# Spectral mixing per frequency in a two-layer convolution kernel: phased weights, signed identities and four small transfers in place of tap weights

## The chip, the cores and the metric

The kernel runs on one NeuronCore of one Trainium2 chip. The metric is the device time of one launch in microseconds (us), smaller is better; the table below gives the median of three runs. A second source of numbers is one execution recorded by the hardware profiler: when each engine's instruction began, how long it took, and what it waited for.

Engine names in the rows: PE is TensorE (matmuls), PEld its weight loads, DVE is VectorE, ACT is ScalarE, POOL is GpSimd, SP is SyncE, which here only issues DMA transfers (SPq).

## The reference, cut to what matters

An input x of 16 images with 64 channels of 128 x 128 pixels passes through two residual layers. Both begin with a group normalisation over pairs of channels. The first adds a 3 x 3 convolution whose taps are equal along the last axis, and a low-pass spectral product in 16 x 16 frequencies; the second is a Winograd-like convolution in 10 x 10 tiles with per-frequency complex weights.

```python
def _L0_conv_ref(x, conv_w, conv_b, bias):
    w2d = broadcast(conv_w[..., None])                 # 3 taps, repeated along the last axis
    conv_out = conv(x, w2d, padding=1) + conv_b
    x_fft = fftn(x, axes=(2, 3))[..., :16, :16]
    k_fft = fftn(pad(w2d), axes=(2, 3))[..., :16, :16]
    out_fft = einsum('bcxy,kcxy->bkxy', x_fft, k_fft)  # the product that the change rewrites
    return real(ifftn(out_fft, s=(H, W))) + conv_out + bias

def _L1_conv_ref(x, weight_re, weight_im):
    tiles = 10 x 10 windows of padded x, step 8        # 256 tiles of an image
    Xre, Xim = t2d(tiles)
    Yre, Yim = complex product over channels with (weight_re, weight_im), each frequency by itself
    return middle 8 x 8 of inverse t2d(Yre, Yim)

x = x + _L0_conv_ref(_gn(x), ...)
x = x + _L1_conv_ref(_gn(x), ...)
```

## The kernel before, in words

All 16 images run one after the other, two buffers deep (`U = 2`). The work is software-pipelined by hand: while an image is in its second layer, the first layer's spectrum of the next image is made in its gaps. Each engine has its own program, written in the order in which it runs, with semaphores between them; `upto(it, u, n, k)` is the semaphore value after k events of image (it, u). Nothing reorders it, so an instruction that waits holds everything behind it on its engine.

One repetition (one image) of PE's program, in `image` of the tensor block:

1. `convolve`: the 3 x 3 convolution of this image (L964, L970, L980), and between its steps the row DFT of the next image (`rows_dft`, L883, transposed in L896). Behind it stand six filler matmuls, `keep_busy` (L870), which multiply the identity by itself.
2. The statistics of the convolved image. DVE adds the last convolution rows, runs BATCH_NORM_STATS (L501) and aggregates them (L507); PE's first `mean` (L864, a matmul with one column) averages over the group; DVE takes the spread (L513 to L515), PE's second `mean` averages that; then DVE and ACT make the scale (L520 to L531) and the three engines DVE, ACT and POOL write the normalised image `xn` in bands (L585, L751, L445, then the long bands L452 on POOL). Between and behind the two means PE runs the 16 column-DFT matmuls of the next image (`columns_dft`, L904, 128 x 128 stationary, 32 columns), cut 2, 4 and 10, and three more fillers.
3. `pixels_and_spectra`, group 0: DVE gathers windows of 8 tiles (`gather`, L602, SBUF to SBUF), PE transposes them (L1025), ACT copies out (L773), PE transforms (L1038), DVE and ACT copy the result to `spec` (L621, L786). Then the products of group 0 (`products`, L1057), and the same for group 1.
4. `transpose`, group 0: 16 fills of one PSUM bank each (L1082). Each fill goes through ACT (L812, the fp16 high part), then DVE (L633, the fp16 low part, which needs the high part); four banks, so fill n needs L633 of fill n - 4. After fills 3, 6, 9 and 12 (`MIXED_AFTER`) PE issues one `mix` matmul of the next image (L914, 384 columns: all taps of all frequencies at once), and ACT copies it out (`mixed`, L737). Before its first fill ACT scales the spectrum (`spectrum_normalised`, L731, L733). Behind the last fill stands `sum_taps` (L920, six matmuls of 256 columns).
5. `products`, group 1, with the inverse transforms of group 0 between (L1109). PE's product fill 3 waits for DVE's `summed` (L557, L558), since both use the PSUM bank `wide[3]`. DVE's order there is: the 16 L633, `summed`, four box sums of the next image (L552, in turns with POOL's L420, L421), then the results (L643), of which result 0 releases PE's inverse 2.
6. `transpose`, group 1, then `rows_inverse` (L930) of the next image, which needs `z_t`, then the rest of the inverses and `coefficients` (L948).

SP's queue, in order, for each image: x rows for the row DFT (`rows_of_channels`, L312), stores of the image two back (L321), more rows, the image halves (L328), then 33 transfers of row pairs (`row_pairs`, L345), the later ones each behind a wait for a product fill of group 1.

At the start, before the first repetition, the same steps run for image 0 with nothing beside them: spectrum, mix, sum, `rows_inverse`. POOL meanwhile adds the two weight tensors (L482, four instructions).

## Time and profile before

| | |
|---|---|
| median of 3 runs | 2569.69 us |
| lowest and highest | 2559.27 and 2576.85 us |
| the profiled execution | 2587.95 us |
| span of its trace | 2586.2 us |
| PE, DVE, ACT, POOL busy | 93%, 70%, 49%, 28% |
| mean granted TensorE clock | 0.968 of full speed |

The profiled execution is 18.3 us above the median, and 1.75 us longer than its span. A row of the timeline gives start, duration, engine, line, operation, output<-input, shapes, a count of merged instructions, and in brackets the idle time before and its releaser. A matmul of fp32 data counts as two records (x2), a transpose or an fp16 matmul as one. A row of busy time by stretch gives start:end and length, then the busy time and instructions of PE, PEld, DVE, ACT and POOL, then the mean granted TensorE clock, the DMA share and GB/s.

### The profile page before, as it was taken

How to read it: one execution, taken by the hardware profiler on the slowest of the kernel's cores; microseconds unless marked ns; L12 is line 12 of the kernel's file. 1: busy time of each engine (PE TensorE's matmuls, PEld its weight loads, DVE VectorE, ACT ScalarE, POOL GpSimd, SP SyncE). 2: the span in 40 equal slices, each digit the busy share in tenths (PEclk: the TensorE clock that was granted, in tenths of full speed). 3: DMA queues.
4: the chain of work that ended last, by engine and by line, in shares of the span. 5: the costliest groups of instructions: out<-in, count | busy, mean ns of one | idle time of the engine just before them, and what ended most of it. 6: DMA issues, size and time to landing. Idle time of an engine off the chain costs nothing.

```text
span 2586.2 us, 65632 instructions
## 1 busy us (share of the span) xinstructions
PE 2413.6 (93%) x27876; PEld 1959.3 (76%) x27876; DVE 1812.4 (70%) x3219; ACT 1262.4 (49%) x2194; POOL 718.0 (28%) x984
## 2 busy tenths in 40 slices
PE   1799999999999999999999999999999999999987
PEld 1488695978869688695977869688695978869686
DVE  2377676777758677576777768677776876758755
ACT  1256354554636446364554636456354654636444
POOL 3515123141420415113151330415123141420410
PEclk8799999999999999999999999999999999999989
DMA  9504517063450714518063360714427062360402
GB/s 262 177 13 125 138 52 211 14 185 65 112 151 18 207 40 115 148 35 218 12 176 87 86 177 14 220 30 135 128 58 205 14 184 66 107 156 14 119 1 66
DMA packets 221702, 280.79 MB, mean 109 GB/s; under 512 B 15588, under 2 KB 212708, under 8 KB 212964
## 3 DMA queue, kind: packets, MB, share of 16 engines
q1 hardware_dynamic: 219680, 275.05, 39.5%
q8 instruction: 222, 3.64, 0.6%
q10 hardware_dynamic: 1732, 1.54, 0.2%
q14 instruction: 68, 0.56, 0.1%
HBM read 209.42 MB, written 67.11 MB: 107 GB/s over the span
## 4 chain that ended last, share of the span: by engine, by line
PE 78%; DVE 13%; issue 3%; ACT 3%; SPq 2%; POOL 0%; DMA 0%; DVEq 0%; POOLq 0%; ACTq 0%
PE pw L1057 14%; PE pw L1038 14%; PE ps L964 9%; PE ps L1109 7%; PE ps L1025 7%; DVE u L633 6%; PE ps L970 5%; PE ps L1082 4%; DVE s_x L621 4%; PE ps L980 3%; PE pw L883 3%; PE pw L948 2%; PE pw L904 2%; PE pw L920 2%; PE pw L870 1%
## 5 line engine op out<-in xcount | busy, mean ns | idle before, releaser
L420 POOL TENSOR_TENSOR pairs<-s_x 128x504 f32<-128x504 f32 (+1 forms) x272 | 278.1, 1023 | 1045.4 <-DMA s_x<-in_x_dram 835.8
L1038 PE MATMUL pw<-fwd,xp 100*128 100x100 f32 x4096 | 544.7, 278 | 11.3 <-DVE s_x L621 5.5
L1038 PEld LDWEIGHTS pw<-fwd,xp 100*128 100x128 f32 x4096 | 510.4, 196 | 22.8 <-DVE s_x L621 9.5
L621 DVE COPY s_x<-pw 64x400 f32<-64x400 f32 x768 | 439.9, 573 | 124.7 <-PE pw L1038 115.9
L773 ACT COPY xp<-ps 100x512 f32<-100x512 f32 x512 | 297.7, 585 | 286.5 <-PE ps L1025 285.5
L1057 PE MATMUL pw<-wf,s_x 128*128 128x128 f32 x3200 | 394.9, 279 | 8.6 <-issue 8.6
L1057 PEld LDWEIGHTS pw<-wf,s_x 128*128 128x128 f32 x3200 | 371.1, 192 | 12.0 <-issue 11.2
L801 ACT COPY u<-pw 128x512 f32<-128x512 f32 (+1 forms) x416 | 235.2, 569 | 281.3 <-PE pw L1057 281.3
L633 DVE TENSOR_TENSOR u<-ps,u 100x512 f16<-100x512 f32 x512 | 313.3, 682 | 47.3 <-ACT u L812 44.5
L1025 PE MATMUL ps<-ident,s_x 128*100 128x128 f32 x2048 | 321.5, 284 | 15.0 <-DVE s_x L602 14.7
L501 DVE BATCH_NORM_STATS2 st<-xr 128x6 f32<-128x512 f32 x512 | 318.3, 682 | 22.7 <-DMA xr<-in_x_dram 17.9
L572 DVE TENSOR_TENSOR xr<-ps,xr 128x512 f32<-128x512 f32 x256 | 164.7, 685 | 235.9 <-PE ps L980 235.9
L1082 PE MATMUL ps<-ident,u 128*100 128x128 f32 x2048 | 278.5, 278 | 12.9 <-ACT u L801 7.4
L812 ACT CAST u<-ps 100x512 f16<-100x512 f32 x512 | 278.9, 594 | 14.0 <-PE ps L1082 11.7
L1082 PEld LDWEIGHTS ps<-ident,u 128*100 128x100 f32 x2048 | 214.4, 128 | 88.3 <-DVE u L633 63.1
L1025 PEld LDWEIGHTS ps<-ident,s_x 128*100 128x100 f32 x2048 | 248.6, 141 | 19.2 <-issue 17.5
L964 PE MATMUL ps<-s_x,ws 128*64 128x512 f32 x1024 | 245.4, 597 | 0.7 <-DVE xr L572 0.7
L643 DVE TENSOR_TENSOR xr<-ps,xr 128x512 f32<-128x512 f32 x256 | 172.6, 689 | 102.7 <-PE ps L1109 101.4
L708 ACT COPY u<-pw 128x512 f32<-128x512 f32 x64 | 37.5, 586 | 402.6 <-PE pw L883 402.6
L1109 PE MATMUL ps<-inv,u 100*128 100x64 f16 x6144 | 210.8, 194 | 15.2 <-DVE u L633 11.9
L1109 PEld LDWEIGHTS ps<-inv,u 100*128 100x128 f16 x6144 | 203.4, 99 | 25.0 <-DVE u L633 18.1
L602 DVE COPY s_x<-u 128x800 f32<-128x800 f32 x256 | 171.7, 676 | 65.5 <-POOL u L452 29.1
(83 smaller groups left out, 2389.5 us busy)
## 6 DMA issues: line engine op xcount, KB each, us to landing
xr<-in_x_dram SPq DMA_DIRECT2D x64, 1024.0 KB, 16.5
out_dram<-xr SPq DMA_DIRECT2D x64, 1024.0 KB, 10.3
s_x<-in_x_dram SPq DMA_DIRECT2D x496, 128.0 KB, 3.0
xp<-in_x_dram SPq DMA_DIRECT2D x128, 256.0 KB, 5.2
u<-in_x_dram SPq DMA_DIRECT2D x128, 256.0 KB, 5.0
wf<-in_p_w_dram SPq DMA_DIRECT2D x1, 3200.0 KB, 11.6
xr<-in_q_w_dram SPq DMA_DIRECT2D x1, 3200.0 KB, 18.7
s_x<-in_x_dram SPq DMA_DIRECT2D x16, 96.0 KB, 2.5
```

What stands on the lines that cost most here:

```text
L420: pool.tensor_tensor(two[:, :, 1:W - 1], dst[:, :, 0:W - 2], dst[:, :, 2:W], ALU.add).then_inc(pool_step, 1)
L501: return dve.bn_stats(st[:, m, :], x1[:, 4 * m:4 * m + 4, :].rearrange("p r w -> p (r w)"))
L621: ins = dve.tensor_copy(dst, src[:, v])
L633: dve.tensor_tensor(low, ps[(n + 2) % 4][0:PX, :].rearrange("p (o h t) -> p t h o", o=4, h=2), high, ALU.subtract).then_inc(t2_low, 1)
L773: act.copy(px[n % 2][0:PX, :], ps[2 + n % 2][0:PX, :]).then_inc(t1_done, 1)
L812: act.copy(qt[0][0:PX, :, :, 4 * n:4 * n + 4], ps[(n + 2) % 4][0:PX, :].rearrange("p (o h t) -> p t h o", o=4, h=2)).then_inc(t2_high, 1)
L964: pe.matmul(banks[par][C * h:C * h + C, :], ws[:, C * par:C * par + C], s[:, r:r + 4, :].rearrange("p r w -> p (r w)"), start=True, stop=F ...
L1025: ins = pe.transpose(ps[2 + n % 2][0:PX, P * j:P * j + P], tile, ident[:, :])
L1038: ins = pe.matmul(pw[(m // 2) % 2][:, m % 2, PX * j:PX * j + PX], px[m % 2][0:PX, P * j:P * j + P], fwd[0:PX, :], start=True, stop=True)
L1057: ins = pe.matmul(wide[n % 4][:, P * j:P * j + P], spec[:, 4 * n + j, :], wf[:, 4 * n + j, :], start=True, stop=True)
L1082: ins = pe.transpose(ps[(n + 2) % 4][0:PX, P * j:P * j + P], yt[:, 4 * n + j, :], ident[:, :])
L1109: ins = pe.matmul(ps[n % banks][:, KEPT * j:KEPT * j + KEPT], qt[v][0:PX, t, :, :].rearrange("p h o -> p (h o)"), inv[0:PX, KEPT * w:KEPT ...
```

## The change

The spectral product is computed in another way, and the means move.

- **Columns.** The column DFT now writes real and imaginary parts in separate blocks of 16 (`dft` is regrouped). It stays 16 matmuls, all behind the second mean. The first mean stands directly behind the row DFT; between the means stand four fillers; the six fillers in front and the three behind are gone.
- **Complex product.** After fill 3, `combine`: eight fp32 matmuls (128 rows, 64 output partitions, 256 columns) with the identity or the negated identity add real and imaginary parts. ACT then scales them out of PSUM (`spectrum_normalised`, now here).
- **Mixing per row frequency.** After fill 9, `mix`: 16 matmuls, each with a 128 x 32 stationary operand and 64 columns, into four column groups. Their weights `wk` (tap weights times phases, summed over taps) are made once by POOL at the start, in five instructions of 128 x 1024. L914, L737 and L920 are gone, and the constants for them (768 and 384 columns) are no longer loaded.
- **Moving the result.** DVE copies the sum out in four copies of 32 x 256 and adds the bias; four DMAs (`by_column_rank`) move it to the layout that `rows_inverse` reads. They stand on SP's queue behind the row pairs, and on ACT's queue at the start. `rows_inverse` and the next rows for the row DFT wait for them.

```diff
-            def mixed(it, u, q):
-                act.wait_ge(y_full, upto(it, u, 4, q + 1))
-                act.copy(y_t[:, q, :], wide[q][:, 0:2 * K0 * C]).then_inc(y_done, 1)
...
             def summed(it, u):
                 dve.wait_ge(z_full, upto(it, u, 1, 1))
-                link(dve.tensor_copy(z_t, wide[3][:, 0:4 * C]))
-                dve.tensor_tensor(z_t[0:1, 0:C], z_t[0:1, 0:C], brow[:, :], ALU.add).then_inc(z_done, 1)
+                for cg in range(3, -1, -1):
+                    ins = dve.tensor_copy(z_raw[:, cg:TRUNC:4, :],
+                                          wide[3][2 * TRUNC * cg:2 * TRUNC * cg + 2 * TRUNC, 0:4 * C].rearrange("p (f o) -> p f o", o=C))
+                link(ins)
+                dve.tensor_tensor(z_raw[0:1, 0, :], z_raw[0:1, 0, :], brow[:, :], ALU.add).then_inc(z_out, 1)
...
+        def by_column_rank(eng, it, u):
+            eng.wait_ge(z_out, upto(it, u, 1, 1))
+            row = 20 * W
+            for kg in range(Z_DMAS):
+                src = bass.AP(tensor=xp[:, :].tensor, offset=kg * row, ap=[[4 * row, 8], [C, TRUNC], [1, C]])
+                dst = bass.AP(tensor=xp[:, :].tensor, offset=12 * W + C * kg, ap=[[row, P], [1, C]])
+                eng.dma_start(dst, src).then_inc(z_done, 16)
...
+            def combine(it, u):
+                pe.wait_ge(uu_out, upto(it, u, 1, 1))
+                out = wide[0].rearrange("p (k m r n) -> p r k m n", m=4, r=2, n=4)
+                for r in range(2):
+                    for part in range(2):
+                        for h in range(2):
+                            lower = h ^ r ^ part
+                            sign = minus if (part and lower) or (h and not r and (part ^ lower)) else ident
+                            ins = pe.matmul(out[C * h:C * h + C, r], sign[:, C * lower:C * lower + C],
+                                            u_t[:, :, part, :].rearrange("p k (m n) -> p k m n", n=4),
+                                            start=(part == 0), stop=(part == 1))
...
+                for k in range(TRUNC):
+                    f, cg = k // 4, k % 4
+                    ins = pe.matmul(wide[3][2 * TRUNC * cg:2 * TRUNC * cg + 2 * TRUNC, C * f:C * f + C], x_t[:, k, :], wk[:, k, :],
+                                    start=True, stop=True)
...
             def rows_inverse(it, u):
-                pe.wait_ge(z_done, upto(it, u, 1, 1))
+                pe.wait_ge(z_done, upto(it, u, 16 * Z_DMAS, 16 * Z_DMAS))
...
-                if more:
-                    columns_dft(it, u + 1, range(0, 2))
                 pe.wait_ge(conv_done, upto(it, u, CONV_FILLS, CONV_FILLS))
                 mean(it, u, 1, 0)
-                if more:
-                    columns_dft(it, u + 1, range(2, 6))
+                keep_busy(4, wide[1])
                 mean(it, u, 1, 1)
                 if more:
-                    columns_dft(it, u + 1, range(6, TRUNC))
-                keep_busy(3, wide[1])
+                    columns_dft(it, u + 1, range(TRUNC))
...
+            pool.wait_ge(phase_in, 16 * 2)
+            w_of = [w[:, C * a:C * a + C].unsqueeze(1).to_broadcast([P, TRUNC, C]) for a in range(K0)]
+            at = [phase[:, a, :].unsqueeze(2).to_broadcast([P, TRUNC, C]) for a in range(K0)]
```

In the changed program the line numbers are 24 to 32 higher: L864, L870, L904, L1025, L1038, L1057, L1082 become L888, L894, L928, L1057, L1070, L1089, L1114.

PE's program between the convolution and the tile transposes (L896 is the transposed row DFT, L864 a mean, L870 a filler, L904 a column matmul, L1025 a tile transpose), before:

```order
L896 MATMUL pw<-ident,u 128x128 x8
L870 MATMUL pw<-ident 128x128 x6
L904 MATMUL pw<-dft,u 128x32 x2
L864 MATMUL ps<-sm,gmean 128x1
L904 MATMUL pw<-dft,u 128x32 x4
L864 MATMUL ps<-sm,gmean 128x1
L904 MATMUL pw<-dft,u 128x32 x10
L870 MATMUL pw<-ident 128x128 x3
L1025 MATMUL ps<-ident,s_x 100x128 x8
```

The same place in the changed program (L888 mean, L894 filler, L928 column matmul, L1057 tile transpose):

```order
L920 MATMUL pw<-ident,u 128x128 x8
L888 MATMUL ps<-sm,gmean 128x1
L894 MATMUL pw<-ident 128x128 x4
L888 MATMUL ps<-sm,gmean 128x1
L928 MATMUL pw<-dft,u 128x32 x16
L1057 MATMUL ps<-ident,s_x 100x128 x8
```

Six fillers and two column matmuls no longer stand in front of the first mean, and all 16 column matmuls stand between the second mean and the first tile transpose.

PE's program in the transposes of group 0 and behind them (L1082 a fill's transposes, L914 and L920 the old mixing, L1057 a product, L1109 an inverse), before:

```order
L1082 MATMUL ps<-ident,u 100x128 x16
L914 MATMUL pw<-wm,xp 128x384
L1082 MATMUL ps<-ident,u 100x128 x12
L914 MATMUL pw<-wm,xp 128x384
L1082 MATMUL ps<-ident,u 100x128 x12
L914 MATMUL pw<-wm,xp 128x384
L1082 MATMUL ps<-ident,u 100x128 x12
L914 MATMUL pw<-wm,xp 128x384
L1082 MATMUL ps<-ident,u 100x128 x12
L920 MATMUL pw<-xp,taps 128x256 x6
L1057 MATMUL pw<-wf,s_x 128x128 x20
L1109 MATMUL ps<-inv,u 128x64 x24
```

And in the changed program (L1114 a fill's transposes, L943 `combine`, L953 `mix`, L1089 a product, L1138 an inverse):

```order
L1114 MATMUL ps<-ident,u 100x128 x16
L943 MATMUL pw<-xp,ident 64x64x4
L943 MATMUL pw<-xp,minus 64x64x4 x3
L943 MATMUL pw<-xp,ident 64x64x4 x3
L943 MATMUL pw<-xp,minus 64x64x4
L1114 MATMUL ps<-ident,u 100x128 x24
L953 MATMUL pw<-wk,xp 32x64 x16
L1114 MATMUL ps<-ident,u 100x128 x24
L1089 MATMUL pw<-wf,s_x 128x128 x20
L1138 MATMUL ps<-inv,u 128x64 x24
```

Nothing stands any longer between the last transpose and the first product.

SP's queue from the row pairs on, changed program (L358 row pairs, L305 the new transfers, L325 rows for the row DFT, L334 a store):

```order
L358 DMA s_x<-in_x_dram 64x4x128 x25
L305 DMA xp<-xp 128x1x64 x4
L325 DMA xp<-in_x_dram 128x2x256 x4
L334 DMA out_dram<-xr 64x4096 x2
L325 DMA u<-in_x_dram 128x2x256 x8
```

Only the second of these rows is new; the rows and the store stand behind it.

## Rows read from the trace of the kernel before

**Rows 1.** Busy time by stretch, three images from L507's end to the first product.

```profile
292.20:324.50 32.30, 30.18 (x255) 29.55 (x254) 24.21 (x46) 15.74 (x29) 9.20 (x12) 0.95 0.03 7
755.10:789.10 34.00, 33.09 (x255) 32.38 (x254) 22.61 (x47) 15.79 (x29) 9.21 (x12) 0.85 0.04 9
1228.90:1259.40 30.50, 28.97 (x255) 27.95 (x254) 23.60 (x47) 15.68 (x29) 9.41 (x12) 1.00 0.10 20
```

**Rows 2.** Timeline of the first of these images, 291 to 300 us: means, fillers, columns.

```profile
291.56 1.50 PE L870 MATMUL pw<-ident 128*128 128x128 f32 x12
291.60 0.58 DVE L507 BATCH_NORM_AGGREGATE sm<-st 128x2 f32<-128x96 f32 x1
...
293.39 0.36 PE L864 MATMUL ps<-sm,gmean 128*128 128x1 f32 x2
...
293.61 1.06 PE L904 MATMUL pw<-dft,u 128*128 128x32 f32 x8
...
294.50 0.36 PE L864 MATMUL ps<-sm,gmean 128*128 128x1 f32 x2
...
297.54 1.06 DVE L602 COPY s_x<-u 128x800 f32<-128x800 f32 x2
...
298.71 1.46 PE L1025 MATMUL ps<-ident,s_x 128*100 128x128 f32 x6
```

**Rows 3.** Busy time by stretch, first of these images, before and after 296.6 us.

```profile
292.20:296.60 4.40, 4.40 (x41) 4.35 (x41) 1.73 (x10) 0.94 (x3) 0.00 (x1) 1.00 0.19 45
296.60:300.00 3.40, 3.40 (x18) 3.36 (x18) 1.88 (x4) 1.89 (x4) 1.87 (x3) 0.50 0.00 0
```

**Rows 4.** Timeline, same image, 305 us: DVE's gather beside POOL's last band.

```profile
304.98 2.79 POOL L452 TENSOR_SCALAR u<-xr,sm 128x2944 f32<-128x2944 f32 x1
305.29 2.90 DVE L602 COPY s_x<-u 128x800 f32<-128x800 f32 x1
```

**Rows 5.** Timeline, same image, 359 to 378 us: transposes of group 0 and the products.

```profile
359.53 0.72 ACT L731 ACTIVATE xp<-xp,sm 128x512 f32<-128x512 f32 x1
...
361.08 10.13 DVE L633 TENSOR_TENSOR u<-ps,u 100x512 f16<-100x512 f32 x16 [1.28 <-ACT u L812]
...
369.38 2.76 PE L920 MATMUL pw<-xp,taps 128*128 128x256 f32 x12
...
371.97 4.63 PE L1057 MATMUL pw<-wf,s_x 128*128 128x128 f32 x40
372.17 0.42 DVE L557 COPY xp<-pw 128x256 f32<-128x256 f32 x1 [0.96 <-PE pw L920]
372.63 0.21 DVE L558 TENSOR_TENSOR xp<-xp,brow 1x64 f32<-1x64 f32 x1
...
377.34 0.69 DVE L643 TENSOR_TENSOR xr<-ps,xr 128x512 f32<-128x512 f32 x1 [0.30 <-PE ps L1109]
```

**Rows 6.** The chain that ended last, 413 to 419 us: matmuls in parallel parts of the array.

```profile
413.68 1.77 PE ps L964 x8
...
417.64 1.02 PE pw L883 x32
```

**Rows 7.** Timeline, same image, 387 to 400 us: SP's last row pairs, then `rows_inverse`.

```profile
387.73 3.26 SPq L345 DMA_DIRECT2D s_x<-in_x_dram  x5
...
399.21 1.15 PE L930 MATMUL pw<-xp,rows 32*128 32x256 f32 x16
```

**Rows 8.** Timeline of the start: POOL's first weight addition, the bias addition, `rows_inverse`.

```profile
75.46 6.93 POOL L482 TENSOR_TENSOR wf<-wf,xr 64x3200 f32<-64x3200 f32 x1
...
82.71 6.75 DVE L558 TENSOR_TENSOR xp<-xp,brow 1x64 f32<-1x64 f32 x1
...
89.51 2.09 PE L930 MATMUL pw<-xp,rows 32*128 32x256 f32 x16 [7.37 <-DVE xp L558]
```

**Rows 9.** Row pairs (L345), issue to landing: minimum, median, maximum.

```profile
DMA to landing us min/median/max: 2.2/3.0/7.5
```

**Rows 10.** Waits, whole run: `coefficients` (L948); us in total, times, longest.

```profile
PE pw L948 <- issue: 14.6, 7, 4.1
```

More of the change, by code:

```diff
@@ L851, in _ @@
             spectrum_normalised(0, 0)
-            for q in range(4):
-                mixed(0, 0, q)
+            by_column_rank(act, 0, 0)
             high_parts(0, 0)
@@ L1149, in _ @@
             columns_dft(0, 0, range(TRUNC))
-            pe.wait_ge(const_late, 16 * 10)
-            mix(0, 0, range(4))
-            sum_taps(0, 0)
+            pe.wait_ge(const_late, 16 * 8)
+            combine(0, 0)
+            pe.wait_ge(wk_step, 2 * K0 - 1)
+            mix(0, 0)
             rows_inverse(0, 0)
```

120 lines of the change are left out of this document (59 added, 61 removed).

## The prediction

> **What bounds the kernel now.** I read the busy shares first: PE 93%, DVE 70%. The kernel is PE's program, with places where PE waits for a chain through other engines. So an edit is worth what it takes off PE, or off such a chain, at its own place. Then I read the stretches by stage over the images, then the timeline at the two places that the change touches. The changed steps occur 15 times (they belong to the next image, and the last has none), plus once at the start.
>
> From L507's end to the first product takes 32.3 us in the first image of [rows 1], 34.0 in the second, 30.5 in the third. PE has the same records in all three; what differs is its granted clock, 0.95, 0.85 and 1.00. Most images are like the first. [Rows 3] show when the clock falls: up to 296.6 PE is busy in 4.40 of 4.40 us at full clock (2.4 GHz), with fillers and then 32-column matmuls, and then it has 0.50 (1.2 GHz). So busy time as such does not hold the clock there.
>
> **Place 1, means and columns.** L507 ends at 292.18, but the first mean starts at 293.39, because six fillers (1.50 us) and two columns stand in front [rows 2]. That is 1.21 us on the chain statistics, mean, mean, scale, normalised image, gather. In the changed order PE is idle then, so the mean starts about 0.15 us after L507: 1.06 us gained. Between the means it was 1.11 us. Four fillers at 1.50/6 = 0.25 us take 1.0 in place of four columns at 1.06: 0.05 gained. The chain therefore reaches DVE's gather about 1.1 us earlier.
>
> PE itself now has 16 columns between the second mean and the first tile transpose. At 1.06/4 = 0.265 us they take 4.2 us at full clock, so the transposes could start 0.1 + 4.2 after the second mean. The gather L602 gave its first tile 297.54 + 0.53 = 298.07, 3.6 after that mean, and the transposes L1025 began at 298.71, 4.2 after it [rows 2]. PE's own side thus gains only about 1.1 - 0.1 = 1.0 where the clock had fallen as here, and some 0.6 where it had not (there PE waited for the gather already, and now for its columns).
>
> Which side counts later? The tile transposes run into POOL's last band: a gather that starts 0.31 us after L452 takes 2.90 us in place of 0.53 [rows 4, 2]. POOL's bands start from the same scale and move 1.1 us earlier, so where this collision decides, the whole 1.1 us comes through. Against it stands the clock. The three dense fillers behind the columns are gone, and a half-clock stretch that begins in the columns may end later. Ends: 1.1 us gained per image if the clock behaves as now; a loss of 34.0 - 32.3 = 1.7, less 0.6 of earlier start, so 1.1 us lost, if every image goes like the second of [rows 1]. I take 0.7 gained, nearer to the first, since the mean clock of the run, 0.968, leaves little room for long ones: 15 x 0.7 = 10.5 us.
>
> **Place 2, transposes of group 0.** DVE runs the 16 L633 without a gap in 10.13 us, 0.633 each [rows 5]; four mixing matmuls on PE and four ACT copies fit beside them. Taking these away gains nothing. What stood bare is L920: the last transpose is done, and PE spends from 369.38 to 371.97, 2.59 us, before its products. That goes.
>
> Added on PE: `combine`, eight matmuls for 64 output partitions. Four such with 512 columns take 1.77 us as two pairs side by side [rows 6]; eight with 256 columns are the same columns, 1.8 us. Nothing in the trace has a 128 x 32 stationary operand. The nearest row is L883: 16 matmuls, also into 32-partition column groups, with 256 columns each, in 1.02 us [rows 6]. The other end is a column matmul, 16 x 0.265 = 4.2 us. I take 1.0, nearest to L883. Fills 4 to 15 leave PE slack (DVE needs 0.633 a fill), so the 1.8 hides, and of the 1.0 perhaps 0.3 reaches DVE.
>
> On ACT the scaling (L731, 0.72, and a small add, 1.0 together) stood in front of its first copy, and DVE was idle 1.28 for it [rows 5]. Now DVE starts 1.0 us earlier and loses about 1.0 after fill 3, when ACT waits for `combine` and scales. These cancel. DVE's 16th L633 still ends near 371.2.
>
> What is late next is DVE. Before, it had one copy (0.42) and the add (0.21), ended at 372.84, and PE had not yet reached product fill 3, which waits for it. A copy of 256 elements takes its time from the elements of one partition, so I price four copies of 32 x 256 at 0.42 each (bounds: 0.15 to 0.42, the lower an estimate from the 0.21 of L558, almost all fixed cost). DVE ends at 371.2 + 0.3 + 4 x 0.42 + 0.21 = 373.4. PE starts its products at about 369.4, needs fill 3 at 372.1, and waits till 373.5. Before, fill 3 started at 371.97 + 3 x 0.91 = 374.7. Gain 1.2; with the bounds of the copies 1.1 to 2.2. I take 1.15, so 15 x 1.15 = 17.3 us. Of the 2.6 us taken from PE, over half is given back to DVE.
>
> Behind that, DVE's four box sums and result 0 need 377.34 - 372.84 = 4.5 us after the add. Result 0 is then done at 378.6, and PE wants it for inverse 2, about 3.4 us after inverse 0. Inverse 0 comes about 1.9 us after fill 3, so inverse 2 at 378.8. No wait, but no slack either.
>
> **The four transfers.** SP's last row pair is issued by 391.0, and PE wants `rows_inverse` at 399.21 [rows 7]. Both move together. Four issues at 3.26/5 = 0.65 us are 2.6, and with the median landing of a row pair, 3.0 [rows 9], the last lands at 396.6: hidden, with 2.6 us to spare. With the longest landing, 7.5, it is 1.9 us late. What is queued behind on SP is the rows for the next row DFT and a store of 2 MB; they start 5.6 us later. PE needs these rows only in the next convolution, far behind `rows_inverse`. But [rows 10] show seven waits in `coefficients`, up to 4.1 us and 14.6 in total, that nothing in the program releases, and stores run just before this place. I take them for the fetch of PE's own instructions, queued behind data. With the store 5.6 us later such waits could be more frequent; I put 3 us in the sum for all images.
>
> **The start.** The bias addition there takes 6.75 us since POOL's weight addition holds DVE up [rows 8]. New: `combine` at half clock 3.5, scaling 1.0, mix 2, copies 1.7, from 72.5 on, so the add asks at about 81. It then gets through when POOL's first addition ends (75.46 + 6.93 = 82.4), before the second; plus 2 us of issue and 2.5 of landing gives 87.1 against 89.51: 2.4 us gained. If it misses that moment, it waits for the second addition and the transfers come on top: 4.5 lost. POOL's five new instructions run before its first box sum and are hidden by the loading of x. The Trainium skill (SBUF — State Buffer, the section on the port that VectorE and GpSimd share) says that an instruction with two SBUF inputs beside a GpSimd instruction waits for all of it. The trace agrees with 6.75 us; without that rule one would put the add at 0.2 us and this term at 4.5 us gained.
>
> **Sum.** 10.5 + 17.3 + 2.4 - 3 = 27.2 us off 2587.95, the profiled execution: 2560.8 us. The median of the runs is 18.3 us lower, so I forecast 2542.5 us for the median. The runs before lie within 17.6 us of each other, so about 1% is what can be told from no change.
>
> **Rivals.**
> - *All of it comes through.* Place 1 gives 1.1 us and place 2 1.5 us, since DVE's copies are short: 15 x 2.6 + 2.4 = 41 us, median 2528. For it: the collision of [rows 4] recurs in most images. Against: four copies of 256 elements. 0.2.
> - *The clock takes place 1 back.* Idle time stands in front of the mean, all columns are in one piece and the fillers behind are gone; the clock falls earlier and stays down as in the second image of [rows 1]: 15 x 1.1 lost in place of 10.5 gained, sum 0, median 2569.5. For it: [rows 3], the narrow matmuls did it already. Against: the third image had the same columns and full clock. The Trainium skill (TensorE: Matmul & The Clock Gate, on the clock gate) has the clock follow how busy PE has been and would make the removed fillers the cause; here a PE without a gap lost it too. 0.2.
> - *PE's instructions come late (slower).* Place: `coefficients`. The store waits on SP for the four transfers and now overlaps the densest part of PE's program. Price 4.1 us an image, the longest of [rows 10]. If all 15 have it, 61.5 less the 14.6 of now, 47 us against 30 gained (the sum without its 3): 17 us slower, median 2587. It decides from (30 + 14.6)/15 = 3.0 us an image on. Against: the store lasts as long as before and only moves. 0.08.
> - *The narrow matmuls cost like columns (slower).* `mix` at 4.2 us holds the transposes up 3 us more: 45 us lost against 27 gained, median 2588. Decides from 1.8 us over my price. 0.05.
> - *The change does not do what it says*, for instance combine's pairs do not run side by side (3.5 us): 1.7 us more per image, of which DVE sees 1.5, sum about 5 us gained, median 2565. 0.05.
>
> **How the numbers follow.** The forecast has 0.42, with its own range 2533 to 2553. The range leaves out about one in ten at each end: 2515 lies below the first rival by the bound of short copies, 2578 reaches past the second by some waits of [rows 10]. Faster by over 1% is below 2544: half of the forecast's chance and more, 0.29, and the first rival, 0.2, so 0.49. Slower by over 1% is above 2595: the tails of the slow rivals, 0.07. The rest is 0.44.
>
> **What would show it.** Right: the mean within 0.3 us of L507; no matmul between the last group-0 transpose and the first product; PE waiting about a microsecond before product fill 3 with DVE's copies as releaser; `rows_inverse` not waiting for a DMA; 16 matmuls of `mix` in about 1 us. Wrong: a mean clock below 0.96 with longer half-clock stretches; DMA as releaser of `rows_inverse`; far more than seven waits, or 14.6 us, in `coefficients`; copies of 32 partitions in under 0.2 us each.

## The result and the profile after

The changed kernel is slower by 0.6%: 2594.39 us (median of 20 runs, 2568.98 to 2622.39) against 2574.19 us for the kernel before (20 runs, 2559.27 to 2582.21), ratio 1.0058 with a 95% interval of 1.0039 to 1.0076. The ratio leaves out three runs of the changed kernel that were over 1.5% above its fastest, so it is smaller than the 20.2 us between the medians. Forecast were 2542.5 us and a range up to 2578, so sign and range were both missed; the difference itself is within 1%. The profiled execution has a span of 2596.8 us against 2586.2.

First the page of the changed kernel: its busy shares, its instruction queue among the DMA queues, and the chain that ended last. Behind them the longest waits of PE and SP (us in total, times, longest).

```profile
PE 2387.3 (92%) x28176; PEld 1933.1 (74%) x28176; DVE 1820.1 (70%) x3267; ACT 1240.8 (48%) x2130; POOL 733.1 (28%) x989
...
q8 instruction: 224, 3.67, 0.6%
...
PE 73%; DVE 18%; issue 4%; ACT 3%; SPq 2%; DMA 0%; DVEq 0%; ACTq 0%
```

```profile
PE pw L981 <- issue: 32.7, 10, 4.6
...
PE pw L1089 <- DVE xp L587: 15.9, 15, 1.1
```

PE's busy share fell from 93% to 92% while it got less to do. L981 is `coefficients`, L948 of before: 14.6 us in seven waits [rows 10] became 32.7 us in ten, for nothing that the program releases. The second row of waits is the one that the prediction expected ahead of product fill 3.

To see where time went I took, for each of the 15 images that have a next one, the starts of the same instructions in the timeline and averaged the stretches between them (the last column over 14, since the last image's convolution is shorter), in us:

| kernel | L507's end (after: L533) to first product | first product to first inverse of group 0 | to `coefficients` | `coefficients` to first convolution matmul | to the next L507's end |
|---|---|---|---|---|---|
| before | 32.40 | 51.99 | 27.59 | 7.32 | 36.03 |
| after | 32.34 | 50.70 | 27.51 | 9.50 | 36.27 |

Place 2 gave 1.29 us an image, place 1 gave 0.06, and the stretch behind `coefficients` took 2.18. Over 15 images that is 19.4 and 0.9 us gained against 32.7 lost. The start gained 2.5 us, the end 1.5, and the stretch to the next image lost 3.4 (14 times 0.24): together with 1.2 in the third column some 10 us slower, as the spans say. Of the 2.18 us, 1.4 are idle time of PE in stops of over 0.05 us (1.12 before, 2.54 after); the rest goes with the clock, which was at half for 0.68 us of this stretch before and for 2.57 after.

The timeline of the same image, at place 1:

```profile
293.29 0.58 DVE L533 BATCH_NORM_AGGREGATE sm<-st 128x2 f32<-128x96 f32 x1
...
294.02 0.35 PE L888 MATMUL ps<-sm,gmean 128*128 128x1 f32 x2 [0.60 <-DVE sm L533]
...
294.23 1.14 PE L894 MATMUL pw<-ident 128*128 128x128 f32 x8
...
295.35 3.74 PE L928 MATMUL pw<-dft,u 128*128 128x32 f32 x32
...
298.15 1.06 DVE L631 COPY s_x<-u 128x800 f32<-128x800 f32 x2
...
298.92 1.06 PE L1057 MATMUL ps<-ident,s_x 128*100 128x128 f32 x8
```

The mean starts 0.15 us behind L533's end at 293.87, where it was 1.21 [rows 2]. The gather L631 starts 4.28 us behind that end, before it was 5.36. Yet the whole stretch gained nothing on average, and the windows of two images say why. They begin and end some 0.4 us behind the stretch. After the length stand the busy us of PE, PEld, DVE, ACT and POOL, then the granted clock, the DMA share and GB/s; the last row is a part of the second:

```profile
294.30:323.65 29.35, 28.20 (x250) 27.46 (x250) 23.87 (x46) 15.22 (x29) 9.41 (x12) 1.00 0.04 9
766.20:800.95 34.75, 34.21 (x250) 33.73 (x250) 23.90 (x46) 15.41 (x29) 8.87 (x12) 0.80 0.03 6
...
768.90:782.40 13.50, 13.50 (x66) 13.19 (x66) 7.24 (x11) 4.23 (x7) 8.87 (x12) 0.51 0.00 0
```

Where the clock stays full the stretch takes 29.4 us; [rows 1] have 30.5 at full clock, so 1.1 us are gained there. In the image at 766.20 PE is busy in 13.50 of 13.50 us at half clock, and 34.8 us go by. Ten of the 15 images have half-clock time in this stretch, 6.8 to 13.7 us of it. The five others are at 29.4. In the kernel before 14 of the 15 had some, but never over 10.2 us: 78 us in all against 116 now.

Place 2 and `coefficients`, in the timeline of the same image (SPq rows are issues on SP's queue):

```profile
364.48 0.65 PE L953 MATMUL pw<-wk,xp 128*32 128x64 f32 x32
365.06 3.29 PE L1114 MATMUL ps<-ident,u 128*100 128x128 f32 x24
368.19 2.84 PE L1089 MATMUL pw<-wf,s_x 128*128 128x128 f32 x24
...
370.07 1.72 DVE L584 COPY xp<-pw 32x256 f32<-32x256 f32 x4
371.82 0.21 DVE L587 TENSOR_TENSOR xp<-xp,brow 1x64 f32<-1x64 f32 x1
...
372.09 2.05 PE L1089 MATMUL pw<-wf,s_x 128*128 128x128 f32 x16 [1.06 <-DVE xp L587]
...
389.50 2.67 SPq L305 DMA_DIRECT2D xp<-xp  x4
393.45 1.91 SPq L325 DMA_DIRECT2D xp<-in_x_dram  x4
395.41 1.20 SPq L334 DMA_DIRECT2D out_dram<-xr  x2
...
401.48 1.66 PE L981 MATMUL pw<-ident,u 128*64 128x128 f16 x52
406.94 0.85 PE L981 MATMUL pw<-ident,u 128*64 128x128 f16 x12 [3.80 <-issue]
407.72 5.30 PE L1138 MATMUL ps<-inv,u 100*128 100x64 f16 x96
```

And the windows there, of 2 us each:

```profile
400.00:402.00 2.00, 2.00 (x72) 1.95 (x70) 2.00 (x4) 0.14 (x1) 1.78 (x4) 1.00 0.88 254
402.00:404.00 2.00, 1.15 (x42) 0.98 (x36) 1.46 (x3) 1.81 (x3) 1.92 (x3) 1.00 1.24 320
404.00:406.00 2.00, 0.00 (x0) 0.00 (x0) 0.00 (x0) 1.03 (x2) 1.78 (x4) 1.00 0.49 156
406.00:408.00 2.00, 1.06 (x18) 0.89 (x19) 0.00 (x0) 0.16 (x1) 1.21 (x1) 0.69 0.03 8
408.00:410.00 2.00, 2.00 (x42) 2.00 (x40) 0.69 (x1) 0.85 (x1) 0.00 (x0) 0.50 0.00 0
```

PE runs 72 matmuls and 70 weight loads in 2 us while the 1 MB of rows and the 2 MB store keep the DMA engines full. In the middle of the transposes it stops at 403.1. It goes on at 406.9, when the DMA share has fallen, and the 96 inverse matmuls behind the stop run at half clock: 5.30 us in place of 2.97. So this stop costs 3.80 + 2.33 = 6.1 us.

### The profile page after: what moved, and what is told of

It reads as the page before. It is cut to its first block, busy times and chain, and to the rows that moved or that the text cites. A ratio compares the mean times of both kernels' runs of the same rounds, so it can differ in the third digit from the quotient of the medians.

```text
span 2596.8 us, 66286 instructions
## 1 busy us (share of the span) xinstructions
PE 2387.3 (92%) x28176; PEld 1933.1 (74%) x28176; DVE 1820.1 (70%) x3267; ACT 1240.8 (48%) x2130; POOL 733.1 (28%) x989
## 3 DMA queue, kind: packets, MB, share of 16 engines
q8 instruction: 224, 3.67, 0.6%
## 4 chain that ended last, share of the span: by engine, by line
PE 73%; DVE 18%; issue 4%; ACT 3%; SPq 2%; DMA 0%; DVEq 0%; ACTq 0%
PE pw L1070 15%; PE pw L1089 13%; PE ps L997 9%; DVE u L662 9%; PE ps L1138 7%; PE ps L1057 7%; PE ps L1003 5%; DVE s_x L650 4%; PE ps L1114 3%; PE pw L928 3%; PE ps L1013 3%; PE pw L981 3%; PE pw L907 2%; PE pw L943 1%; DVE xp L584 1%
## 5 line engine op out<-in xcount | busy, mean ns | idle before, releaser
L435 POOL TENSOR_TENSOR pairs<-s_x 128x504 f32<-128x504 f32 (+1 forms) x272 | 296.8, 1091 | 1007.8 <-DMA s_x<-in_x_dram 813.6
L1070 PE MATMUL pw<-fwd,xp 100*128 100x100 f32 x4096 | 560.6, 284 | 13.5 <-DVE s_x L650 6.9
L1070 PEld LDWEIGHTS pw<-fwd,xp 100*128 100x128 f32 x4096 | 526.2, 201 | 26.3 <-DVE s_x L650 11.9
L1089 PE MATMUL pw<-wf,s_x 128*128 128x128 f32 x3200 | 399.0, 279 | 24.5 <-DVE xp L587 15.9
L1089 PEld LDWEIGHTS pw<-wf,s_x 128*128 128x128 f32 x3200 | 371.1, 192 | 29.9 <-DVE xp L587 18.7
L1057 PE MATMUL ps<-ident,s_x 128*100 128x128 f32 x2048 | 327.9, 288 | 3.4 <-DVE s_x L631 3.4
L1114 PE MATMUL ps<-ident,u 128*100 128x128 f32 x2048 | 280.4, 279 | 18.3 <-DVE u L662 8.0
L1114 PEld LDWEIGHTS ps<-ident,u 128*100 128x100 f32 x2048 | 210.8, 128 | 84.4 <-DVE u L662 72.6
L1057 PEld LDWEIGHTS ps<-ident,s_x 128*100 128x100 f32 x2048 | 254.4, 144 | 5.4 <-issue 3.4
L1138 PE MATMUL ps<-inv,u 100*128 100x64 f16 x6144 | 217.1, 196 | 17.3 <-DVE u L662 11.9
L1138 PEld LDWEIGHTS ps<-inv,u 100*128 100x128 f16 x6144 | 209.8, 100 | 27.4 <-DVE u L662 18.1
L737 ACT COPY u<-pw 128x512 f32<-128x512 f32 x64 | 37.5, 586 | 402.7 <-PE pw L907 402.7
L631 DVE COPY s_x<-u 128x800 f32<-128x800 f32 x256 | 163.6, 644 | 69.3 <-PE ps L1057 33.8
```

The costliest lines, as they stand in the source:

```text
L435: pool.tensor_tensor(two[:, :, 1:W - 1], dst[:, :, 0:W - 2], dst[:, :, 2:W], ALU.add).then_inc(pool_step, 1)
L1057: ins = pe.transpose(ps[2 + n % 2][0:PX, P * j:P * j + P], tile, ident[:, :])
L1070: ins = pe.matmul(pw[(m // 2) % 2][:, m % 2, PX * j:PX * j + PX], px[m % 2][0:PX, P * j:P * j + P], fwd[0:PX, :], start=True, stop=True)
L1089: ins = pe.matmul(wide[n % 4][:, P * j:P * j + P], spec[:, 4 * n + j, :], wf[:, 4 * n + j, :], start=True, stop=True)
L1114: ins = pe.transpose(ps[(n + 2) % 4][0:PX, P * j:P * j + P], yt[:, 4 * n + j, :], ident[:, :])
L1138: ins = pe.matmul(ps[n % banks][:, KEPT * j:KEPT * j + KEPT], qt[v][0:PX, t, :, :].rearrange("p h o -> p (h o)"), inv[0:PX, KEPT * w:KEPT ...
```

## The experiments

All are compared with the kernel before on the same chip, and profiled. "Stretch" is the mean from `coefficients` to the first convolution matmul, the fourth column above: 7.32 us before, 9.50 after, and 5.76 with no wait in it. Lines cut from an edit are marked by dots. In the expectations, "taps" are the first convolution matmuls.

**The transfers on ACT's queue.** To take the transfers out of SP's way and nothing else.

```diff
-                if not first:
-                    by_column_rank(sp, it, u)
...
+                    if moves and 5 <= n < 9:
+                        by_column_rank(act, it, u + 1, range(n - 5, n - 4))
```

> The changed kernel, but the four transfers of an image stand on ACT's queue, one behind each of the product copies 5 to 8 of group 1, so that SP's rows and store are issued as early as in the kernel before. Theory S (the store, held back 4 to 5 us by the transfers, now lies over PE's densest instructions and delays the fetch of them): the waits in coefficients fall from 32.7 us (10 over a microsecond) to about 15 us, the time falls by 20 to 35 us against the changed kernel, to 0.993 to 0.998 of the kernel before. Theory C (the time went into TensorE's clock behind the columns): the waits don't matter, and the time stays at 1.006 within 0.003.

Measured: 2558.22 us, ratio 0.992 (0.9893 to 0.9946); stretch 7.55 us. Its waits fell to 19.0 us, where I had expected about 15:

```profile
PE pw L982 <- issue: 19.0, 12, 2.5
```

With nothing changed but the queue, the change is 0.8% faster instead of 0.6% slower. So the new arithmetic is not what costs; what stands behind the transfers on SP is. Part of the difference between the two profiled executions, 1.04 us an image, lies in the first stretch (31.30 us here, 32.34 there), where the clock varies.

**The rows and the store held back in the kernel before.** The opposite: the harm without the change.

```diff
                         sp.wait_ge(z_full, upto(it, u, 1))
+                        if it:
+                            sp.wait_ge(t2_low, upto(it - 1, u, T2_ALL, T2_FILLS + 7))
```

> The kernel before with one more wait on SP: the rows for the next row DFT, and the store behind them, wait for the seventh low part of group 1, some 4.4 us later than now; nothing else is changed. Theory S: waits in coefficients rise from 14.6 us to about 30 us or more, and the time by 15 to 30 us, ratio 1.006 to 1.012. Theory C: no change, 1.000 within 0.003.

Measured: 2632.21 us, ratio 1.0206 (1.0181 to 1.0232), more than the 1.006 to 1.012 expected; stretch 10.41 us. The stops reach into the inverse (L1111) as well:

```profile
PE ps L1111 <- issue: 35.1, 11, 5.4
...
PE pw L950 <- issue: 10.9, 6, 3.7
```

**Each half of the change alone.** The kernel before with the new order of means and columns, and the kernel after with the old order. The edit of the first; the second has it the other way round.

```diff
-                    keep_busy(6, wide[1])
...
-                if more:
-                    columns_dft(it, u + 1, range(2, 6))
+                keep_busy(4, wide[1])
...
+                    columns_dft(it, u + 1, range(TRUNC))
```

> The kernel before with the means, fillers and columns in the order of the changed one, the mixing left as it was. Theory C: half-clock stretches of 10 to 14 us in about half of the images, L507's end to the first product between 29.4 and 34.8 us with a mean near 32.3, and so no gain or a small loss, 1.000 to 1.005. Theory S alone (the clock is not worse): 15 times 1.1 us gained, ratio 0.994.

> The changed kernel with the means, fillers and columns in the order of the kernel before. Theory S: the first product of group 0 to inverse 0 gains 1.3 us per image (19 us), the waits in coefficients stay near 33 us and eat it, ratio 1.000 to 1.005. Theory C: with the old order the clock is back and the mixing gains its 19 us, ratio 0.992.

Measured: means alone 2572.06 us, ratio 0.9967 (0.9936 to 0.9998), first stretch 32.20 us; mixing alone 2605.61 us, ratio 1.0097 (1.0072 to 1.0122), first product to inverse 50.70 and stretch 10.50 us. The loss sits in the mixing half; it is larger than the 1.000 to 1.005 that I expected of it. That the clock alone explains the result falls with these two, which on that theory would have had 1.000 to 1.005 and 0.992.

**The store of group 0 behind rows 4 to 12.** Three kernels with the same one edit: on the ACT queue variant, on the kernel after, and on the kernel before.

```diff
                     rows_of_channels(it, u, range(0, 4))
-                    store(it - 1, u, 0)
                     rows_of_channels(it, u, range(4, XH_BUFS))
+                    store(it - 1, u, 0)
                     store(it - 1, u, 1)
```

> The kernel of e1_act_queue with the store of the previous image's group 0 moved behind the loads of rows 4 to 12, so that it stands just ahead of the store of group 1. Theory S (the store, wherever it lies in the stretch from the coefficients' product to the inverse products, delays PE's instructions, and the stretch to the taps is what it delays): the mean from the coefficients to the taps goes from 7.55 us to about 5.8 (the transposes' waits for their instructions go), 26 us in 15 images, ratio to e1_act_queue 0.990, to the kernel before 0.982 (0.977 to 0.987). Rival R (the cost is the rows' or just any transfer's): the wait stays at 1.5 to 2 us an image and the ratio at 0.992. Rival V (the store costs in the convolution, where the DMA engines are busy 0.97 of the time): the stretch from the taps to the next image rises above 36.1 us by up to 8 us and the ratio goes above 1.00.

> The kernel after with nothing changed but the place of the store of the previous image's group 0: behind the loads of rows 4 to 12. The four transfers stay on SP and the rows 0 to 3 stay held back by them. Theory S: the mean from the coefficients to the taps falls from 9.50 us to 5.8 to 6.5, 45 to 55 us in 15 images, ratio to the kernel before about 0.985 (0.980 to 0.990). Rival R (what is late are the rows, or the four transfers themselves disturb): ratio stays at 1.003 or above. Rival V (the store costs in the convolution): the stretch after the taps rises above 36.3 us by as much as the one before it falls, ratio about 1.00.

> The kernel before with the same move of the store of group 0 and nothing else. Theory S: the mean from the coefficients to the taps falls from 7.32 us to about 5.8, 23 us, ratio 0.991 (0.987 to 0.995): so the kernel before paid this wait too, and the change only made it larger. Rival R: ratio 1.00. Rival V: above 1.00, the stretch after the taps above 36.0 us.

Measured: on the ACT variant 2532.25 us, ratio 0.9835 (0.9804 to 0.9866), stretch 5.86; on the kernel after 2535.80 us, ratio 0.984 (0.9806 to 0.9874), stretch 5.76; on the kernel before 2560.20 us, ratio 0.9937 (0.9909 to 0.9964), stretch 5.76. The stretches after it are 36.02, 36.14 and 36.02 us, so nothing is paid back in the convolution. In the windows of the kernel after with the store moved PE passes the same instructions without a stop, and later runs beside full DMA engines too:

```profile
390.00:392.00 2.00, 2.00 (x75) 1.95 (x72) 2.00 (x4) 1.05 (x2) 1.83 (x3) 1.00 0.00 0
392.00:394.00 2.00, 2.00 (x72) 1.91 (x67) 1.12 (x3) 2.00 (x3) 1.81 (x2) 1.00 0.03 8
...
400.00:402.00 2.00, 2.00 (x13) 0.61 (x13) 0.00 (x0) 1.53 (x2) 0.00 (x0) 1.00 1.01 300
```

At 400 us a DMA share of 1.01 does no harm: PE takes 13 matmuls and 13 weight loads there in 2 us, not 72 and 70. The rows held back by the transfers cost nothing either; they still are held back in the second of these kernels.

**The store first.** Order: store, then rows 0 to 3, in the kernel after.

```diff
-                    rows_of_channels(it, u, range(0, 4))
                     store(it - 1, u, 0)
+                    rows_of_channels(it, u, range(0, 4))
```

> The kernel after with the store of the previous image's group 0 issued ahead of rows 0 to 3 and of their wait, right behind the four transfers: about 3.2 us earlier than in the kernel after (392.2 instead of 395.4 us in the profile's fifth image), 1.2 us earlier against PE's chain than in the kernel before. Theory S (what decides is how far the store's two megabytes reach into the transposes of the coefficients, the densest instructions of PE): the mean from the coefficients to the taps falls from 9.50 us to between 5.8 and 7.5, ratio to the kernel before 0.984 to 0.995. Rival R (a full DMA load anywhere behind the product delays PE, or the rows do, which are now last): it stays at 9 us or above and the ratio at 1.003 or above.

Measured: 2612.79 us, ratio 1.0123 (1.0079 to 1.0166), stretch 10.70 us: my expectation failed. The issues on SP in that kernel:

```profile
390.77 2.67 SPq L305 DMA_DIRECT2D xp<-xp  x4
393.49 1.19 SPq L334 DMA_DIRECT2D out_dram<-xr  x2
394.73 9.29 SPq L325 DMA_DIRECT2D xp<-in_x_dram  x4
```

The store did start earlier, but the rows now queue behind it, four issues in 9.29 us, and the three megabytes together end later, not earlier: from 2.5 to 4.5 us behind the start of `coefficients` the DMA share is 0.79 in this kernel (406 to 408 us) and 0.49 in the kernel after (404 to 406 us). So it is not the store's start that decides; when the DMA engines come free would fit. Whether loads count like the store was open.

**Rows and store apart.** Both on the kernel before, with the wait of the second experiment: once for the rows alone, with the store moved away, once for the store alone, with the rows as early as before. The edit of the second of these:

```diff
+                    sp.wait_ge(t2_low, upto(it - 1, u, T2_ALL, T2_FILLS + 7))
                     store(it - 1, u, 0)
```

> The kernel of e7_before_store_moved (no store in this stretch) with rows 0 to 3, one megabyte of loads, held back until the seventh low part of group 1, as e2_store_late held them together with the store. Theory L (any transfers that fill the DMA engines while PE runs its inverse products and the coefficients' transposes keep its next instructions away until they are through, stores and loads alike; how long is set by their total): one megabyte is through in some 4 us instead of 12, before the instructions at hand run out, so the mean from the coefficients to the taps stays between 5.8 and 6.3 us, ratio to the kernel before 0.993. Theory W (loads delay PE as such, at one third of what the three megabytes of e2 did, 10.41 - 5.76 = 4.65 us): 7.3 us, ratio 1.003. Theory O (only the store does): 5.76 us exactly, 0.993 too, and e14 shows the whole of e2's wait.

> The kernel before with its rows 0 to 3 as early as they were and only the store of group 0 (two megabytes) held back until the seventh low part of group 1. Theory L (total and end of the lump count): the store ends some 3 us earlier than in e2_store_late, so the mean from the coefficients to the taps is between the kernel before's 7.32 and e2's 10.41, about 8 to 9 us, ratio 1.005 to 1.012. Theory O (only the store does it): 10.4 us as in e2, ratio 1.02. Theory W': under 7 us, ratio under 1.00.

Measured: the rows alone 2558.25 us, ratio 0.9938 (0.9914 to 0.9961), stretch 5.76 us; the store alone 2598.49 us, ratio 1.009 (1.0064 to 1.0117), stretch 9.03. One megabyte of loads, at this place, costs nothing by itself:

```profile
394.00:396.00 2.00, 2.00 (x15) 1.23 (x14) 2.00 (x5) 1.96 (x4) 1.78 (x4) 1.00 0.83 271
396.00:398.00 2.00, 1.68 (x20) 1.07 (x20) 2.00 (x4) 1.50 (x4) 1.92 (x3) 1.00 0.74 247
398.00:400.00 2.00, 1.65 (x57) 1.66 (x58) 1.93 (x4) 1.92 (x4) 1.78 (x4) 1.00 0.02 6
```

It is through before the dense instructions begin. Behind two megabytes it adds 1.4 us (9.03 to 10.41). So the theory that only the store counts, which wanted 10.4 for the store alone, falls, and so does the one that each megabyte costs its share.

**What puts these runs in one order.** I took two times for each image of each trace but the last, which has no next image to load for. The first is when the DMA engines come free: the end of the last half microsecond with a DMA share of 0.3 or more, counted from the start of `coefficients`. The second comes from the instruction queue (q8 on the page). The page gives 3.67 MB in 224 packets there, 16.4 KB each; with the instruction streams' 4.23 MB (q8 and q14) for 66286 instructions, 64 bytes each, one packet is some 256 instructions. PE also runs 256 instructions (matmuls and weight loads) on average between the starts of two packets. So I call a packet late by the time from PE's 256th instruction behind the start of the packet before to its own start, and took the latest packet near `coefficients`. Means in us:

| kernel | DMA engines free, from the start of `coefficients` | packet late by | stretch |
|---|---|---|---|
| after, store moved | -4.3 | 0.6 | 5.76 |
| before, store moved, rows late | -3.7 | 0.4 | 5.76 |
| before | -0.3 | 3.2 | 7.32 |
| before, means alone | -0.2 | 3.4 | 7.79 |
| after, transfers on ACT | -1.1 | 3.9 | 7.55 |
| before, store alone late | 1.6 | 4.3 | 9.03 |
| after | 2.9 | 4.7 | 9.50 |
| before, rows and store late | 3.6 | 4.9 | 10.41 |
| after, old means | 2.9 | 5.2 | 10.50 |
| after, store first | 4.2 | 5.8 | 10.70 |

Engines that are free 3.7 us ahead cost nothing; free from 1.1 to 0.2 us ahead they go with a stretch some 2 us longer, at 1.6 us behind with 3.3, at 2.9 to 4.2 us behind with 3.7 to 4.9. The lateness of the packet orders the kernels more closely still. Rows and store need no rule of their own for that. One image in four kernels, in us of each trace:

| kernel | start of `coefficients` | a packet starts | PE's 256th instruction behind that | next packet starts | PE stands |
|---|---|---|---|---|---|
| after | 401.5 | 385.7 | 399.1 | 404.5 | 403.1 to 406.9 |
| after, store first | 403.5 | 388.1 | 401.5 | 407.0 | 405.2 to 409.2 |
| after, store moved | 390.2 | 374.4 | 387.9 | 388.4 | not at all |
| before | 403.9 | 385.6 | 398.6 | 398.4 | not at all |

Between two packets 13 to 14 us pass here even without a stop, since PE runs few and long instructions ahead of `coefficients`. What the data adds is that the next packet starts some 5 us late, just when the dense part begins. There PE runs 142 instructions in 2 us, so a packet lasts it 3.6 us, and it runs out. Nine of the kernels have stops of over 1 us at this place, 93 in all. Every one of them ends 2.2 to 2.6 us behind the start of a packet, and in 92 of them PE had run 463 to 536 instructions since the start of the packet before, which is two packets' worth. In the seven kernels without such a stop it never runs more than 459 between two packets. This also says why a lone megabyte does no harm (the packet is on time) and why full DMA engines beside the convolution do none: in the kernel after with the store moved a packet starts 7.1 us late there, at 411.2 us, but PE has run only 392 instructions by then. One thing stays open. A full DMA share does not keep back every packet: in the last row of the table the packet started on time at 398.4 us, beside a share of 1.12. What holds one packet and not another, these traces do not show.

The Trainium skill (Runtime: NRT & Kernel Launch, Instruction fetch mechanics) has the same block, 16 KiB or 256 instructions, and calls the cost of crossing one mostly hidden. Here it was hidden as long as the packet started before PE had run two of them, and otherwise up to 6.0 us were bare (in the kernel after with the old means).

**Two of the four copies on ACT.** For the wait at product fill 3, on the kernel after with the store moved. `summed_odd` is new: ACT copies column groups 3 and 2 ahead of its first product copy.

```diff
-                for cg in range(3, -1, -1):
+                for cg in range(1, -1, -1):
                     ins = dve.tensor_copy(z_raw[:, cg:TRUNC:4, :],
...
+                if more:
+                    summed_odd(it, u + 1)
                 products(it, u, 1)
```

> The kernel of e6_after_store_moved with two of the four copies of the mixed rows taken from DVE to ACT, which runs them ahead of its first product copy. Theory D (PE's wait of 1.06 us in every image ahead of the fourth product fill is for DVE's four copies): the wait falls under 0.2 us, the mean from the first product to the inverse falls from 50.70 to 49.7 us, 15 us in all, ratio to e6_after_store_moved 0.994, to the kernel before 0.978. Rival (ACT's product copies come 0.8 us later and PE waits for them instead): 50.7 us as it was, ratio 0.984. That PE runs into the next image's work earlier changes nothing else.

Measured: 2516.91 us, ratio 0.9763 (0.9733 to 0.9792); first product to inverse 49.83 us, 0.87 less. The line numbers of this variant are 10 higher at the product (L1099 for L1089):

```profile
359.49 0.74 ACT L846 COPY xp<-pw 32x256 f32<-32x256 f32 x2
...
360.55 0.84 DVE L584 COPY xp<-pw 32x256 f32<-32x256 f32 x2
361.43 0.21 DVE L587 TENSOR_TENSOR xp<-xp,brow 1x64 f32<-1x64 f32 x1
...
361.70 2.05 PE L1099 MATMUL pw<-wf,s_x 128*128 128x128 f32 x16 [0.18 <-DVE xp L587]
```

The wait is 0.18 us instead of 1.06. So the wait was for DVE's copies, as the prediction had it, and taking it away is worth about its length.

**The mixing without the wait, and fillers.** The kernel after with the store moved and the old means, for place 1; and six fillers among means and columns, on the ACT variant with the store moved, once as it was and once with the two copies on ACT. The fillers' edit:

```diff
+                if more:
+                    keep_busy(2, wide[1])
...
-                    columns_dft(it, u + 1, range(TRUNC))
+                    for q in range(4):
+                        columns_dft(it, u + 1, range(4 * q, 4 * q + 4))
+                        keep_busy(1, wide[1])
```

> The kernel of e6_after_store_moved with the means and the columns in the order of the kernel before: the mixing alone, without the store's wait. Against e7_before_store_moved it shows place 2 and the start alone, against e6_after_store_moved place 1 alone. Theory of the prediction's sum: 1.15 to 1.3 us an image and 2.4 at the start, about 20 us under e7_before_store_moved, ratio to the kernel before 0.986; place 1 is the 0.3 to 0.7 us an image between it and e6_after_store_moved (5 to 10 us). Rival K (the clock takes place 1 back): it is as fast as e6_after_store_moved, 0.984, or faster.

> The kernel of e5_act_store_late with two fillers in front of the first mean and one behind every fourth column matmul, six 128x128x512-like fillers more in an image. Theory C2 (the stretch of means and columns alone, which are narrow, lets the clock fall to half in over half of the images, and fillers between them hold it): the mean from the aggregates to the first product stays at or under 31.3 us and the images at half clock behind the tile's transposes become fewer than in e5_act_store_late; ratio to e5_act_store_late 0.995 to 1.00. Rival (the fillers are only paid for): the stretch rises by 1 us or more in every image, 15 us, ratio to e5_act_store_late 1.006.

> The kernel of e8_fillers (transfers on ACT's queue, store late, six fillers) with the same two copies on ACT: the candidate for the fastest. Theory D: 15 us under e8_fillers, about 2516 us, ratio to the kernel before 0.977. Rival: here ACT also issues the four transfers behind its product copies 5 to 8, and a late ACT gives part of it back: 0.980 to 0.983.

Measured: old means 2533.02 us, ratio 0.9819 (0.9795 to 0.9843), first stretch 32.22 us; with the new means it was 2535.80, 0.984 and 31.97. The intervals overlap: place 1 is worth nothing that can be told here, where I had expected 5 to 10 us of it. With fillers 2530.60 us, ratio 0.9827 (0.9796 to 0.9859), first stretch 31.98 against 31.75 without; its mean clock is 0.982 against 0.967. With fillers and the two copies 2506.08 us, ratio 0.9716 (0.9694 to 0.9738), the fastest of all. That is 24.5 us under the kernel with fillers alone, and I had expected 15: the copies account for 13 (15 times 0.87), the first stretch for 10.5 (15 times 0.70).

```profile
core 0: 2528.8 us, clock 0.982
```

```profile
core 0: 2504.7 us, clock 0.984
```

With fillers no image has a half-clock stretch of more than 6.8 us in place 1, but every image pays for them: at full clock the stretch is 31.2 us instead of 29.4. In the first of the two kernels gain and price cancel; in the second 14 of 15 images kept full clock there and the stretch is 31.28. Why the second kept it and the first, in every second image (seven of them, 3.4 us at half clock each), did not, these runs don't show.

## Why the prediction was wrong, point by point

- **The step that failed is the cost of the store held back.** The mechanism was named (PE's instructions queued behind data, the place, the evidence in [rows 10]), a shift of 5.6 us too, but it went into the sum with 3 us for all images. It measured 15 x (9.50 - 7.32) = 33 us. The argument against the rival, that the store lasts as long as before and only moves, was the mistake: what counts is when the transfers end against PE's dense stretch, and that moved from 0.3 us ahead of the start of `coefficients` to 2.9 us behind it. In the image shown the store was issued 6.1 us ahead of `coefficients` instead of 10.7, so 4.6 us later against PE, of which 1.3 come from PE being earlier at place 2. The rival's price of 4.1 us an image was near, since the average loss is 9.50 - 5.76 = 3.7 us, of which 1.6 were there before; part of it is what a stop does to the clock (2.3 us in the image shown), which the rival did not name. Its threshold held as well: 3.0 us an image in all, so 2.0 more than the 1.0 of [rows 10], and 2.2 more were measured. Its forecast, 17 us slower, was near the 20 us between the medians, partly by luck, since it counted place 1 as gained. What was wrong was its chance, 0.08.
- **The kernel before paid this wait already.** 7.32 - 5.76 = 1.6 us an image, 23 us in its trace; moving its store took 16 us off the median (2576.42 to 2560.20). The prediction read 14.6 us of such waits and did not ask what removes them.
- **Place 1, 10.5 us, was mis-sized.** The chain got its 1.1 us (gather 1.08 us earlier) where the clock held. Over all images 0.06 us came through in the kernel after. With the store moved it was 0.25 between old and new means on the new mixing, with no difference in the timed runs of that pair, and 0.54 between the kernels before and after (32.51 and 31.97). Alone in the kernel before it gave 0.33% (0.02 to 0.64), 8.5 us. The rival that the clock takes place 1 back was right in this part: the mean clock was 0.956, under the 0.96 that the prediction named as a sign of being wrong, and half-clock time in this stretch rose from 78 to 116 us. The Trainium skill (TensorE: Matmul & The Clock Gate, Part 1: The HAM clock gate) says that activity releases the throttle. The trace bears out only part of it: half clock stayed with PE busy in 13.50 of 13.50 us, in narrow matmuls and the transposes behind them, so busy time as the profile counts it did not lift it.
- **Place 2, 17.3 us, held:** 1.29 us an image against 1.15, 19.4 us. `mix` took 0.65 us (1.0 forecast), the copies 0.42 each, as priced, the wait ahead of fill 3 was 1.06 (1.4), and the first product follows the last transpose directly.
- **The start held:** `rows_inverse` at 86.96 us instead of 89.51, 2.55 us against 2.4; the add took 3.91 us there instead of 6.75. The figure of 4.5 us gained without that rule does not follow from the prediction's own terms, which give 89.51 - (80.7 + 0.2 + 4.5) = 4.1; nothing hangs on it.
- **The four transfers themselves** were hidden everywhere but at the start: `rows_inverse` waited for a DMA once, 9.8 us, there. What stood behind them was not hidden.
- **The sum without its failed term.** 10.5 + 17.3 + 2.4 is 30.2 us. The two kernels with the store moved, before and after, differ by 24.4 us in their medians (2560.20 and 2535.80) and by 28.1 in their spans (2558.4 and 2530.3). The parts of the latter are 8.1 us in the first stretch, 19.2 at place 2 and 3.7 at the start, less 2.9 elsewhere. How near the first of them comes to 10.5 is partly luck, as the clock moves that stretch from run to run.
- **The level** was 4.5 us low: the sum was taken from a median of three runs, 2569.69 us, and that of 20 is 2574.19.

## What to carry to other kernels

A large transfer is not free merely because no engine waits for its data: ask what PE runs while the DMA engines are full, and keep megabytes from ending in or just ahead of a stretch of many short matmuls and transposes; a wait of PE on "issue" in the profile is the sign, and the order of issues on one queue is the lever. When something is put in front of a queue, price everything behind it against the place where it will now end, not by its length. Put big transfers where PE runs few long instructions: moving one line took 2.2% off this kernel.

## What the hardware showed that was not expected

- PE's instructions come as packets of 16.4 KB, one for every 256 of them, on a DMA queue of the page. With 3 MB of data under way the one before the dense part started 4.7 us late on average. PE ran on until it had used two packets' worth (463 to 536 instructions in 92 of 93 stops), stood for up to 4.6 us (5.4 with rows and store late, 6.0 in the kernel after with the old means), and went on 2.2 to 2.6 us behind the packet's start.
- 1 MB in front of the same stretch cost nothing, and full DMA engines beside the convolution, at 26 PE instructions in 2 us, cost nothing either.
- A stop of 3.80 us was followed by half clock for the next 96 matmuls, 5.30 us instead of 2.97; the stop and its aftermath weigh 6.1 us. In the kernel with the transfers on ACT's queue a stop of 1.86 us in the same image was followed by full clock.
- Copies of 32 partitions x 256 elements took as long on DVE (four with their gaps in 1.72 us) as the one of 128 x 256 before (0.42), and two on ACT took 0.74.
